# A convolution block on one Trainium2 core: two 3x3 filter tiles change from nine taps to six planes over the rows, F(4,3)

## The diff under test

The 3x3 filters of tiles A and B are applied as F(4,3) over the rows: from six input rows, six **planes** are formed (sums and differences with factors 4, 2), each is multiplied with the filters of one plane and three columns kx, and four output rows are combined out of the six products. A map of 64 rows is done in four **quarters** of 16 output rows; a plane holds 4 rows x 66 of each channel tile. The six planes are made and used in three pairs.

- Filters: per kx (three **units** for A, three for B) the three taps over ky become six planes of filters. ScalarE copies each tap group in up to two scalings, VectorE combines (`combine_filters`), SyncE stores six planes at once. There is one stage, free when the store has landed. `w_d` grows from 7936 to 14848 columns.
- Loads of the last layer: tile O's filters and `w31_sb` first, then A's; B's behind tile A, over the second half of A's. The edge rows and border vectors are loaded only in the branch for overflow.
- TensorE: `plane_products`, two planes of 256 columns in each bank, 12 terms a plane for A, 6 for B.
- ScalarE evicts them into one buffer `msb`; quarter q waits for the output rows of q - 1.
- VectorE: `planes`, `rows_out` (which add into the residual slots, with the border terms of tile A as small additions), and `pool_job` with scaling and bias of its own; the jobs are ordered anew and all loops of the last layer are unrolled. The statistics of image 1 move between the quarters of tile B.

```diff
-W_PARTS = [(W_A + tap * CT * P, CT * P) for tap in range(TAPS)]
...
+PLANES, QROWS = 6, 4
+QUARTS = SIDE // 16
+PLANE_PAIRS = ((1, 2), (3, 4), (0, 5))
+PLANE = 4 * PAD
+QPX = 4 * SIDE
...
+UNITS_A = 3
+UNITS = 6
+GROUPS_W = 3 * UNITS + CT // 2
...
+JOB_O, JOB_A, JOB_B = (0, 4, 12, 18), (8, 10, 16, 22), (24, 26, 28, 30)
+JOBS = [None] * 32
+for i in range(4):
+    for k in range(4):
+        JOBS[JOB_O[i] + k] = (TILE_O + k % 2, 2 * i + k // 2)
+    for k in range(2):
+        JOBS[JOB_A[i] + k] = (TILE_A, 2 * i + k)
+        JOBS[JOB_B[i] + k] = (TILE_B, 2 * i + k)
...
+            for u in range(UNITS):
+
+                sp.wait_ge(wu_done, u + 1)
+                tiles = CT if u < UNITS_A else MT
+                at = u * PLANES * CT * P if u < UNITS_A else W_B + (u - UNITS_A) * PLANES * MT * P
+                sp.dma_start(w_d[:, at:at + PLANES * tiles * P].rearrange("p (a f) -> p a f", a=PLANES),
+                             wstage[:, 0:PLANES, 0:tiles * P]).then_inc(wp_out, 16)
...
-                sp.dma_start(lw, w_d).then_inc(l1w_in, 16)
-                sp.dma_start(w31_sb, w31.rearrange("(t p) o -> p t o", p=P)).then_inc(l1w_in, 16)
-                sp.dma_start(vb[0:TAPS, :], vb_d).then_inc(l1w_in, 16)
-                for ky in range(3):
-                    src = bass.AP(tensor=edge_d.tensor, offset=ky * PAD, ap=[[1, 3], [PAD, SIDE], [1, SIDE]])
-                    sp.dma_start(edge[3 * ky:3 * ky + 3, :].rearrange("p (y x) -> p y x", y=SIDE), src).then_inc(l1w_in, 16)
+                sp.dma_start(u_o, w_d[:, W_O:W_COLS]).then_inc(l1o_in, 16)
+                sp.dma_start(w31_sb, w31.rearrange("(t p) o -> p t o", p=P)).then_inc(l1o_in, 16)
+                sp.dma_start(u_a, w_d[:, W_A:W_B]).then_inc(l1a_in, 16)
                 barrier(sp, ph(n, PH_OUT))
+
+                sp.wait_ge(g_ps, n * G_IMAGE + G_31)
+                sp.dma_start(u_b, w_d[:, W_B:W_O]).then_inc(l1b_in, 16)
...
+            for g in range(GROUPS_W):
+                if g == 6:
                     normalise(1)
                 act.wait_ge(wp_ps, g + 1)
+                u, ky = g // 3, g % 3
...
+                    if u and ky == 0:
+                        act.wait_ge(wp_out, 16 * u)
+
+                    if ky == 0:
+                        staged(0, 0.25)
+                        ins = staged(PLANES, 1.0)
+                    elif ky == 1:
+                        staged(PLANES + 1, -1.0 / 6.0)
+                        ins = staged(PLANES + 2, 1.0 / 12.0)
+                    else:
+                        ins = staged(PLANES - 1, 1.0)
+                ins.then_inc(wp_sb, 1)
...
+                def evict(tile, bias, first, q, jobs):
+
+                    for pair in range(3):
+                        act.wait_ge(g_ps, gbase + first + 3 * q + pair + 1)
+                        if pair == 0:
+                            act.wait_ge(job_added, jbase + jobs + 4)
...
+                for q in range(QUARTS):
+                    evict(TILE_A, bias_a[:, 0:1], G_A, q, JOB_A[q - 1] + 2 if q else 0)
                 for sk in SPILLS:
                     spill(sk, jbase + 24)

-                act.wait_ge(job_added, jbase + 16 + 4)
+                act.wait_ge(job_added, jbase + JOB_O[3] + 4 + 4)
                 to_map(lambda m: (t31p[:, m, 0:1], t31p[:, m, 1:2]), gbase + G_31)
...
+                for q in range(QUARTS):
+                    evict(TILE_B, prm[:, TILE_B, V_BIAS:V_BIAS + 1], G_B, q, 24 + 2 * q)
...
+                def plane_products(first, u, tiles, v0):
+
+                    for q in range(QUARTS):
+                        for pair in range(3):
+                            a = 3 * q + pair
+                            pe.wait_ge(v_ready, n * V_IMAGE + v0 + a + 1)
+                            pe.wait_ge(g_free, gbase + first + a + 1)
+                            for half, plane in enumerate(PLANE_PAIRS[pair]):
+                                v = vp[:, plane, 0:tiles * PLANE].rearrange("p (t y x) -> p t y x", t=tiles, x=PAD)
+                                for k in range(3 * tiles):
+                                    kx, t = k // tiles, k % tiles
+                                    at = ((kx * PLANES + plane) * tiles + t) * P
+                                    ins = pe.matmul(ps[:, a % 4, half * QPX:(half + 1) * QPX], u[:, at:at + P], v[:, t, :, kx:kx + SIDE],
+                                                    start=(k == 0), stop=(k == 3 * tiles - 1))
+                            ins.then_inc(g_ps, 1)
...
+            def combine_filters(u):
+
+                dve.wait_ge(wp_sb, 3 * u + 3)
+                f = [wstage[:, k, 0:(CT if u < UNITS_A else MT) * P] for k in range(PLANES + 3)]
+                g0, g2, mid6, mid12 = f[PLANES], f[PLANES - 1], f[PLANES + 1], f[PLANES + 2]
+                chain.did(dve.tensor_tensor(f[1], g0, g2, ALU.add))
+                chain.did(dve.scalar_tensor_tensor(out=f[3], in0=g0, scalar=0.25, in1=g2, op0=ALU.mult, op1=ALU.add))
...
+                dve.scalar_tensor_tensor(out=f[3], in0=f[3], scalar=1.0 / 6.0, in1=mid12, op0=ALU.mult, op1=ALU.add).then_inc(wu_done, 1)
...
             count_x(0)
+            combine_filters(0)
             group_norm(1, 2)
+            for u in range(1, UNITS):
+                combine_filters(u)
             slot_tables()
...
+                def planes(src, tiles, q, freed):
...
+                    if freed is not None:
+                        dve.wait_ge(g_ps, freed + 1)
+                    for t in range(tiles):
+                        chain.did(take(v4[1][:, t], d(2, t), -4.0, d(4, t)))
+                        chain.did(take(ta4[:, t], d(1, t), -4.0, d(3, t)))
+                    chain.wait()
+                    step(dve.tensor_tensor(v[2], v[1], ta, ALU.subtract))
+                    chain.did(dve.tensor_tensor(v[1], v[1], ta, ALU.add))
+                    chain.wait()
+                    dve.sem_inc(v_ready, 1)
+                    if freed is not None:
+                        dve.wait_ge(g_ps, freed + 2)
+                    chain.did(dve.tensor_tensor(ta4, d(4), d(2), ALU.subtract))
+                    step(dve.tensor_tensor(tb4, d(3), d(1), ALU.subtract))
+                    chain.did(take(v[3], tb, 2.0, ta))
+                    chain.did(take(v[4], tb, -2.0, ta))
+                    chain.wait()
+                    dve.sem_inc(v_ready, 1)
...
+                def rows_out(job, first, q, border):
+
+                    slot_ = job % 4
+                    dve.wait_ge(g_free, gbase + 4 + first + 3 * q + 3)
+                    for k in range(2):
+                        dve.wait_ge(res_in[slot_ + k], (qbase + job // 4) * 16 + 16)
...
+                    chain.did(dve.tensor_tensor(s12, m1, m2, ALU.add))
+                    chain.did(dve.tensor_tensor(d12, m1, m2, ALU.subtract))
+                    chain.did(dve.tensor_tensor(s34, m3, m4, ALU.add))
+                    chain.did(dve.tensor_tensor(d34, m3, m4, ALU.subtract))
...
+                    chain.did(dve.tensor_tensor(r[:, :, 0:4:2], r[:, :, 0:4:2], twice(s12), ALU.add))
...
+                planes(H4, CT, 0, None)
+                for job in range(JOB_O[0], JOB_O[0] + 8):
+                    pool_job(job)
+                planes(H4, CT, 1, gbase + G_A)
+                rows_out(JOB_A[0], G_A, 0, True)
+                planes(H4, CT, 2, gbase + G_A + 3)
+                rows_out(JOB_A[1], G_A, 1, True)
+                for job in range(JOB_O[2], JOB_O[2] + 4):
+                    pool_job(job)
+                planes(H4, CT, 3, gbase + G_A + 6)
+                rows_out(JOB_A[2], G_A, 2, True)
+                for job in range(JOB_O[3], JOB_O[3] + 4):
+                    pool_job(job)
+                rows_out(JOB_A[3], G_A, 3, True)
...
+                for q in range(QUARTS):
+                    if q == 0:
+                        dve.wait_ge(g_free, gbase + 4 + G_31 + 2 * 3)
+                        planes(T, MT, 0, None)
+                    if q + 1 < QUARTS:
+                        dve.wait_ge(g_free, gbase + 4 + G_31 + 2 * (min(2 * q + 4, CHUNKS - 1) + 1))
+                        planes(T, MT, q + 1, gbase + G_B + 3 * q)
+                    rows_out(JOB_B[q], G_B, q, False)
+                    if n + 1 < IMAGES and q in (1, 2):
+                        count_x(n + 1, (2 * q - 2, 2 * q - 1))
```

321 lines of the change are left out of this document (177 added, 144 removed).

## What the kernel has to compute

```python
acs_main = _conv(x * fuse_weight[0], w_main, 'SAME')
acs_1x1 = _conv(x * fuse_weight[1], w_1x1, 'VALID')
acs_3x3 = _bn(_conv(_bn(_conv(x * fuse_weight[2], w31, 'VALID'), bn31), w33, 'SAME'), bn33)
avg_in = _bn(_conv(x * fuse_weight[3], wa1, 'VALID'), bna1)
pooled = lax.reduce_window(avg_in, 0.0, lax.add, (1, 1, 3, 3), (1, 1, 1, 1), [(0, 0), (0, 0), (1, 1), (1, 1)]) / 9.0
acs_avg = _bn(pooled, bna2)
out = jnp.concatenate([acs_main, acs_1x1, acs_3x3, acs_avg], axis=1)
_, ind = lax.top_k(c_score, c)
out = out[:, ind] * jax.nn.sigmoid(c_score)[ind][None, :, None, None]
...
x = x + _L1_conv_ref(_gn(x), ...)
```

## Where the time went without the edit

| what | us |
|---|---|
| median of 3 runs | 3353.86 (3346.39 to 3358.28) |
| the profiled execution, its own time | 3345.26 |
| its span | 3343.6 |
| mean granted TensorE clock | 0.934 |

### Its profile

How to read it: one execution, slowest core, us unless ns; L and a number is a source line. 1 busy time by engine, 2 the same in 40 slices (tenths; PEclk the granted TensorE clock), 3 DMA queues, 4 the chain that set the end, 5 groups by cost and what they waited for, 6 DMA issues and landing times. The chain is left out here.

```text
span 3343.6 us, 40700 instructions
## 1 busy us (share of the span) xinstructions
PE 2841.7 (85%) x13578; PEld 1391.1 (42%) x13578; DVE 1448.9 (43%) x1464; ACT 692.6 (21%) x818; POOL 634.3 (19%) x867
## 2 busy tenths in 40 slices
PE   3887888819999969998968887884799996999898
PEld 3633333305555524443423333331465553444343
DVE  7259899971222116100223999898213121440000
ACT  0234354330010121001013434452010102110010
POOL 0103342343000003200130232433400000230001
PEclk9899999969999989999989898997899997999999
DMA  8303333345444321100510111222454532120000
GB/s 253 113 25 114 122 106 101 96 136 147 121 130 112 111 79 66 60 13 14 126 42 13 56 52 51 56 67 78 128 134 110 137 108 103 35 78 22 17 13 28
DMA packets 182447, 281.84 MB, mean 84 GB/s; under 512 B 87868, under 2 KB 100055, under 8 KB 180633
## 3 DMA queue, kind: packets, MB, share of 16 engines
q1 hardware_dynamic: 116869, 168.58, 17.5%
q10 hardware_dynamic: 36612, 60.50, 6.0%
q0 software_dynamic: 28816, 50.64, 5.0%
HBM read 179.66 MB, written 129.28 MB: 92 GB/s over the span
## 5 line engine op out<-in xcount | busy, mean ns | idle before, releaser
L1126 PE MATMUL ps<-R 128*32 128x128 f32 x8192 | 628.1, 482 | 122.9 <-DMA R<-in_out_w 122.9
L1126 PEld LDWEIGHTS ps<-R 128*32 128x32 f32 x8192 | 402.6, 129 | 350.6 <-issue 142.1
L1191 PE MATMUL ps<-H,R 128*128 x1152 | 498.7, 593 | 0.0
L1537 DVE SCALAR_TENSOR_TENSOR R<-ps,chan_sb,R 128x512 f32<-128x512 f32 x64 | 131.2, 2293 | 700.3 <-PE ps L1103 700.3
L1191 PEld LDWEIGHTS ps<-H,R 128*128 128x128 f32 x1152 | 216.4, 189 | 280.9 <-issue 280.9
L365 POOL DMA_DIRECT2D cell_d<-R x576 | 305.8, 540 | 6.2 <-issue 6.2
L1648 DVE TENSOR_TENSOR R<-R 128x512 f32<-128x512 f32 x64 | 44.5, 698 | 603.4 <-ACT R L888 583.1
L1087 PE MATMUL ps<-R 128*128 128x432 f32 x512 | 216.6, 587 | 100.1 <-ACT R L761 100.1
L1051 PE MATMUL ps<-H,R 128*128 (+1 forms) x576 | 254.4, 600 | 32.4 <-POOL R L578 32.4
L1185 PE MATMUL ps<-H,R 128*128 x512 | 230.3, 611 | 50.1 <-DMA R<-edge_d 29.3
L1489 DVE TENSOR_TENSOR R<-R 128x1600 f32<-128x1600 f32 x144 | 261.1, 1822 | 4.4
(11 more groups left out here) (162 smaller groups left out, 2159.4 us busy)
## 6 DMA issues: line engine op xcount, KB each, us to landing
cell_d<-zero_d SPq DMA_DIRECT2D x56, 512.0 KB, 8.3
R<-cell_d SPq DMA_DIRECT2D x396, 56.0 KB
R<-cell_d ACTq DMA_DIRECT2D x372, 56.0 KB
R<-proj_d SPq DMA_DIRECT2D x70, 256.0 KB, 4.1
H<-in_x SPq DMA_DIRECT2D x8, 2048.0 KB, 21.9
proj_d<-R SPq DMA_DIRECT2D x64, 256.0 KB
R<-in_x ACTq DMA_DIRECT2D x16, 1024.0 KB, 6.4
mid_d<-R ACTq DMA_DIRECT2D x16, 1024.0 KB, 4.6
```

The source lines that it names most:

```text
L1126: ins = pe.matmul(ps[j * GC:(j + 1) * GC, pr, ct * P:(ct + 1) * P], p_ring[:, slot, g * GC:(g + 1) * GC], w_ring[pr % 2][:, :, :, t, g], s ...
L1191: ins = pe.matmul(ps[:, bank, :], w, src[:, t, bass.ds(row + ky, ROWS), kx:kx + SIDE], start=(q == 0), stop=(not border and q == len(terms ...
```

## On the chip

New time over old: 0.9029, so faster.

The changed kernel takes **3029.39 us** (median of 4 runs, 3020.73 to 3032.86), the kernel before on the same chip 3352.38 (3346.39 to 3358.28). The ratio is 0.9029, 95% interval [0.901, 0.9048]: 9.7% less time. The forecast was 3036 us, with a range of 2985 to 3110. The profiled execution of the changed kernel took 3032.86 us, its span is 3031.2 us; against the span of before that is 312.4 us less, where the prediction's sum had 318.3.

A forecast was written before the change was run, and what follows sets the result against it. TensorE was taken to bound the last layer, with VectorE nearly free. -384.8 + 23 + 16.8 + 5.2 + 30.5 - 9 = -318.3 from 3345.3 gives 3027; adding 8.6 for the median, 3036 us, range 2985 to 3110.

The forecast's parts named there:

- the straight line: TensorE products: interpolating between records of 128 and 512 columns gives 0.218 us at 256, gaining 192.4 us per image.
- The stall of tile A: TensorE waits 9.6 us for VectorE's planes before quarter 3, plus 1.9 of lost clock: 11.5 per image, 23 in all.
- the crossing: Between groups of four pooling jobs, GpSimd issues the next gather only behind the last scatter; taken as 5 us each.
- The statistics and the tail: Image 1's statistics between image 0's tile B quarters cost +16.8 us; final output rows replacing a residual addition cost +5.2.
- The preparation: Before the first layer: filter units, each waiting for the previous store, move the tables' end from 130.5 to 161, +30.5 us.
- The start of the layer: Last layer's beginning: products no longer wait for the edge rows, -4.5 us per image, -9 in all.
- the gap of 10.5 us before stage 31: TensorE's idle time between tile A and the 1x1 product of tile B's input; no change was priced.
- TensorE without any wait: Rival 1, last layer: stalls of 23 and 8.4 us go and the preparation takes +22: 2996 us, chance 0.12.
- VectorE as the bound: Rival 2: every VectorE step a quarter longer, 29 us per image and 8 in the preparation: 3102 us, chance 0.17.
- The weight loads: Rival 4, tiles A and B: loads not hidden behind narrower products, 163 us per image: 3363; chance 0.04, whole or in part.
- The stores: Rival 3, preparation: filter stores slow, every 256 KB taking 2.0 us, +58 there: 3064 us, chance 0.04.
- rival 5: Last layer: VectorE's planes and output rows slowed as on line 1537, factor 2.44: about 3570 us, slower; chance 0.03.

The follow-up runs named there:

- The split: Changed kernel with two of the four pooling jobs ahead of tile A's last-quarter planes moved behind them: 3018.99 us, ratio 0.9014.

## Looking back

### Why the prediction was right

**The bound.** TensorE set the last layer and its products fell as priced. The record of 256 columns takes 0.2162 us at a clock of 1.00, the straight line gave 0.218: 576 x 0.2162 = 124.5 for tile A and 62.3 for tile B, a gain of 132.6 + 61.6 = 194.2 us per image against 192.4. The longer spacing of narrow products in a stream with weight loads, which the Trainium skill (TensorE: Matmul & The Clock Gate, Back-to-back issue gap) gives for 128 columns, does not show here at 256: the record takes half of the 0.430 us of 512 columns within 1%.

**The stall of tile A.** Forecast 9.6 us before quarter 3 and 1.9 of clock; measured 8.5 and 3.2 in image 0, 8.5 and 2.5 in image 1. The 11.5 per image stood for 11.7 and 11.0. Errors inside it met: the output rows ahead of the jobs took 1.1 us less than put and the first pair of planes 1.1 less (a quarter's planes 15.4 rather than 16.9), the crossing and its jobs took 0.8 more, TensorE itself wanted the planes 0.9 earlier, and the clock cost more than one row had shown. The split proved the mechanism, the order of VectorE's work.

**The statistics and the tail.** The prediction had image 0 longer than image 1 by 16.8 - 5.2 = 11.6 us to the last output row; it is 342.9 - 331.8 = 11.1. The stall of tile B is 5.2 us (6.5 forecast). The output rows take 4.7 us, not 5.9. Behind tile B's last product image 1 has 16.4 us where it had 11.1, +5.3 for +5.2. That agreement is luck. The output rows end 3.8 us later behind the last product than the residual addition did. The other 1.5 us are for the most part a term that the prediction left out: a quarter ends in two slots, so GpSimd has two scatters to make (from 3021.13 and 3022.44 us) where it had one. It shows again as the +1.5 in the table's last row, in image 0.

**The preparation.** +28.8 at the tables' end for +30.5. The chain of units is what I said it was: delaying unit 0 by the group norm went through to the end. But its terms were off both ways. The store of 1536 KB landed in 5.1 us, not 6.3, and a unit of half size took 7.7 us, not 9, so that TensorE's last selection group ran at 141.2 and not at 146; and its tail behind took 4.5 + 7.0 us, not 4 + 3.7, at a clock that fell in the corner records. The mis-sized term is the parameters, 3.7 us taken from a row at full clock. I had charged lost clock to pauses alone; the run with these records moved forward shows the same 6.97 us without a pause ahead of them.

**The start of the layer.** -4.2 and -4.3 us for -4.5.

**The step that was missed.** I let the gap of 10.5 us before stage 31 stand, since it was there before. It grew to 14.1 and 14.4, 7.6 us in the sum. The edit that caused it is one that I did not price in that place: the load of tile B's filters is issued as tile A's last product ends, straight into the gap and into the gather that VectorE waits for. I had counted transfers by how long they have to land and not by what they meet. Small gains that I had not priced (a gap of 1.3 us between stage 31 and tile B that is gone in both images, and in image 1 a tile O shorter by 0.9) hid a part of it.

**The rivals.** TensorE without any wait (2996) would have needed both stalls gone. VectorE as the bound (3102) was not near: in the run with a third fewer products it held TensorE up only below some 105 us for tile A. The weight loads stayed hidden, though they fill 87% of the products' time. The stores were no slower than forecast, but faster (5.1 us for 6.3). Strided scaled additions ran at the pace of the groups of before, which takes rival 5 away.

The sum against the profiled execution came to 3027 and the execution to 3032.86; of the 5.9 us between them 8.8 lie in the first layers, 7.6 in the gap, and some 10 of the other sign in the preparation, the products and small gaps. That these nearly cancel is luck: the mechanism was right, and the sum is nearer than its terms.

### What to carry to other kernels

When work moves from a bound engine to an idle one, price the order and not only the sum: the two engines' sums left room here (some 30 us in tile A), and both stalls came where one engine's program stands in the wrong order, the jobs ahead of the planes and the statistics ahead of a quarter. A stall removed shows the next one: follow it to the next place where the same engine is waited for before counting it as gained. Work that nobody waits for at once belongs into a wait that exists anyway, as the statistics into the landing of the last rows. And ask of every transfer that a change retimes what it now runs beside.

### What was not expected of the hardware

- Two branches that are not taken cost 14 us each time beside a load of 2304 KB and 11 without it, with two loads of flags, and some 2.5 us more through the clock of the stage behind them. Reading the flags before the waits took off 5.7 us. What part is the load of a flag and what the jump isn't separated by these runs.
- A gap costs clock beyond itself: stage 31 takes 55.3 us at a granted clock of 1.00 without one and 57.0 to 58.5 behind one of 6 to 15 us (granted clock 0.95 and 0.96 in two of these). Its length mattered little.
- The gather of 3.5 us took 8.2 to land beside a load of 2304 KB. Where such a load was issued 0.1, 0.8, 1.3 and 1.6 us behind a gather, VectorE went on 9.0, 5.9, 3.6 and 3.4 us after the gather's issue.
- The 32 parameter records of 6 columns take 3.74 us at a granted clock of 1.00 and 6.97 at 0.50. The clock fell to that in 36 records of 9 columns, without a pause in 25.8 us of work ahead of them.
- Eight independent scaled additions of 264 elements take 2.84 us, 17% less than eight times the mean of one (0.427 us): the records overlap.
- The same code of the first layer takes between 1050.7 and 1062.3 us over thirteen profiles whose programs differ only in other places; two profiles of one program gave 1060.7 and 1060.3, 1055.1 and 1056.6.
